# Attention unit loads ahead of the same step's weight pieces, and the context in five transfers to places of its own

### What does this kernel compute?

```python
x = x + xattn(layernorm(x), ctx, ctx)
#  q = x @ Wq + bq; k = ctx @ Wk + bk; v = ctx @ Wv + bv       16 heads of 16
#  heads 0-7:  attention inside segments of 256 tokens
#  heads 8-15: every second token, inside segments of 512 tokens
#  out = (sigmoid(x @ Wg + bg) * attention) @ Wo + bo
x = x + ffn(layernorm(x))
#  base SwiGLU MLP (256 -> 704 -> 256), plus the top 2 of 8 expert MLPs of that shape,
#  weighted by a softmax over the two picked logits
```

### What does the change do?

Two things change. In attention, SyncE issues the loads of unit 2i+h before the two `finish` calls that it has in the same step, where it issued them after. In the front part the context is loaded by five transfers (segments 0, 1, 2-3, 4-5, 6-7) to a place for each of the 8 segments, issued beside the loads of x, each with a semaphore of its own; no load of the context waits for a transpose any more. The places of segments 2 to 7 lie where attention later has prob, pT and what follows. TensorE's loop over the segments in the front part is written out, as each segment has another place.

```diff
-        ctx_s = [sb(f"ctx_s{h}", [P, 2 * D]) for h in range(2)]
+        ctx0 = sb("ctx0", [P, 2, 2 * D])
...
+        ctx2 = Zone(zone.at, zone.end).sb("ctx2", [P, NSEG - 2, 2 * D])
...
-        ld_c = [sem(f"ld_c{h}") for h in range(2)]
+        ld_c = [sem(f"ld_c{n}") for n in range(5)]
...
-            def load_ctx(s, h):
-                sp.dma_start(ctx_s[h][:, :], ctx_seg[s]).then_inc(ld_c[h], 16)
+            def load_ctx(s, n, done):
+
+                dst = ctx0[:, s:s + n, :] if s < 2 else ctx2[:, s - 2:s - 2 + n, :]
+                sp.dma_start(dst, ctx_seg[s:s + n].rearrange("s p d -> p s d")).then_inc(done, 16)
...
             for h in range(2):
                 sp.dma_start(x_all[:, h, :], x_seg[h]).then_inc(ld_x[h], 16)
-                load_ctx(h, h)
+                load_ctx(h, 1, ld_c[h])
             load_x(2, ld_x2)
+            load_ctx(2, 2, ld_c[2])
...
             sp.wait_ge(ld_w, 16 * WEIGHT_LOADS)
             load_x(4, ld_x3)
+            load_ctx(4, 2, ld_c[3])
             sp.wait_ge(ld_x3, at(ld_x3, 16))
             load_x(6, ld_x3)
+            load_ctx(6, 2, ld_c[4])
             sp.wait_ge(consts, 1)
             load_raw(0)
             load_raw(1)
             for i in range(1, NSEG // 2):
                 for h in range(2):
-                    sp.wait_ge(ld_c[h], 16 * i)
-                    sp.wait_ge(ct_ps, at(ct_ps, 2 * i + (h - 1)))
-                    load_ctx(2 * i + h, h)
                     store_qk(i - 1, h)
                     finish(2 * i + h - 2)
...
             for i in range(1, UNITS // 2):
-                for n in range(2):
-                    finish(FRONT_CHUNKS + 4 * i + n - 4)
-                sp.wait_ge(s_ps, at(s_ps, 16 * i - 8))
-                load_unit(2 * i, 0)
-                for n in range(2):
-                    finish(FRONT_CHUNKS + 4 * i + n - 2)
-                sp.wait_ge(s_ps, at(s_ps, 16 * i))
-                load_unit(2 * i + 1, 1)
+                for h in range(2):
+                    sp.wait_ge(s_ps, at(s_ps, 16 * i + 8 * h - 8))
+                    load_unit(2 * i + h, h)
+                    for n in range(2):
+                        finish(FRONT_CHUNKS + 4 * i + 2 * h + n - 4)
...
-            def input_tiles(s, h, n):
+            def input_tiles(s, h):
...
-                pe.wait_ge(ld_c[h], 16 * n)
+                pe.wait_ge(ld_c[s if s < 2 else s // 2 + 1], 16)
...
-            with pe.Fori(0, NSEG // 2 - 1) as i:
-                for h in range(2):
-                    input_tiles(2 * i + (h + 1), 1 - h, i + (h + 1))
-                    projections(2 * i + h, h)
-            input_tiles(NSEG - 1, 1, NSEG // 2)
-            projections(NSEG - 2, 0)
-            projections(NSEG - 1, 1)
+            for s in range(NSEG):
+                if s + 1 < NSEG:
+                    input_tiles(s + 1, (s + 1) % 2)
+                projections(s, s % 2)
```

More of the change, by code:

```diff
@@ L882, in input_tiles @@
                 transposes(bank[0], xn[h]).then_inc(xt_ps, 1)
-                pe.wait_ge(ld_c[h], 16 * n)
+                pe.wait_ge(ld_c[s if s < 2 else s // 2 + 1], 16)
                 pe.wait_ge(ct_ev, at(ct_ev, s))
-                transposes(bank[1], ctx_s[h][:, :].rearrange("p (a d) -> p a d", a=2)).then_inc(ct_ps, 1)
+                ctx = ctx0[:, s, :] if s < 2 else ctx2[:, s - 2, :]
+                transposes(bank[1], ctx.rearrange("p (a d) -> p a d", a=2)).then_inc(ct_ps, 1)
             def project(s, bk, w, src, done, free):
@@ L908, in projections @@
                 last.then_inc(v_ps, 1)
-            input_tiles(0, 0, 1)
+            input_tiles(0, 0)
             pe.wait_ge(ld_w, 16 * WEIGHT_LOADS)
-            with pe.Fori(0, NSEG // 2 - 1) as i:
-                for h in range(2):
-                    input_tiles(2 * i + (h + 1), 1 - h, i + (h + 1))
-                    projections(2 * i + h, h)
-            input_tiles(NSEG - 1, 1, NSEG // 2)
-            projections(NSEG - 2, 0)
-            projections(NSEG - 1, 1)
+            for s in range(NSEG):
+                if s + 1 < NSEG:
+                    input_tiles(s + 1, (s + 1) % 2)
+                projections(s, s % 2)
             def scores(g, h, hp, n):
```

### What does the profiler show before the change?

How to read it: one execution, slowest core, us unless ns; L and a number is a source line. 1 busy time by engine, 2 the same in 40 slices (tenths; PEclk the granted TensorE clock), 3 DMA queues, 4 the chain that set the end, 5 groups by cost and what they waited for, 6 DMA issues and landing times.

```text
span 813.4 us, 14629 instructions
## 1 busy us (share of the span) xinstructions
PE 652.3 (80%) x4061; PEld 597.1 (73%) x4062; DVE 374.2 (46%) x860; ACT 322.0 (40%) x853; POOL 252.8 (31%) x212
## 2 busy tenths in 40 slices
PE   4888755776555677575799999999999999999994
PEld 3666644665444566463488999999999999999993
DVE  4542634443334444355468998433333333333331
ACT  2433834554444554431354333333333333333331
POOL 5543222212122221134333222213333432433322
PEclk9989878887777887796899999999999999999998
DMA  7769985344566434579666554265746376462211
GB/s 231 234 214 273 309 223 147 97 125 109 164 155 158 110 128 119 122 272 342 214 217 211 184 195 175 72 247 189 229 125 239 47 249 218 117 199 39 39 27 20
DMA packets 73873, 137.93 MB, mean 170 GB/s; under 512 B 8720, under 2 KB 44304, under 8 KB 73840
## 3 DMA queue, kind: packets, MB, share of 16 engines
q1 hardware_dynamic: 63568, 125.72, 48.6%
q0 software_dynamic: 7488, 10.23, 7.2%
q10 hardware_dynamic: 2784, 1.59, 0.8%
HBM read 82.46 MB, written 55.05 MB: 169 GB/s over the span
## 4 chain that ended last, share of the span: by engine, by line
PE 61%; DMA 10%; SPq 9%; DVE 9%; issue 5%; POOL 3%; ACT 2%; ACTq 1%; POOLq 0%; DVEq 0%
PE bank L1033 9%; PE bank L1034 8%; PE bank L1035 8%; PE bank L946 8%; DMA k_st<-qk_tab 5%; PE bank L1061 5%; PE bank L1064 4%; PE bank L1045 4%; SPq L380 4%; PE bank L1063 4%; POOL hl L553 3%; PE bank L935 3%; PE bank L892 3%; PE bank L926 3%; SPq L377 2%
## 5 line engine op out<-in xcount | busy, mean ns | idle before, releaser
L553 POOL TENSOR_TENSOR hl<-raw,hl 128x768 fp32r<-128x768 f32 x54 | 98.5, 1824 | 308.0 <-DVE hl L1306 168.0
L1528 DVE TENSOR_TENSOR act<-sg,bank 128x384 f32<-128x384 f32 x110 | 57.2, 520 | 173.3 <-PE bank L1035 152.5
L730 ACT ACTIVATE prob<-bank,nmax 128x256 f32<-128x256 f32 x192 | 88.3, 473 | 101.1 <-DVE nmax L1290 100.0
L789 ACT ACTIVATE sg<-bank 128x384 f32<-128x384 f32 x110 | 51.1, 464 | 170.8 <-PE bank L1035 170.8
L926 PE MATMUL bank<-k_st,q_st 128*128 128x512 f32 x96 | 39.8, 502 | 94.4 <-DMA k_st<-qk_tab 93.5
L645 POOL DMA_INDIRECT out<-ye,toki x39 | 61.8, 1585 | 164.9 <-ACT ye L810 120.1
L1290 DVE TENSOR_REDUCE nmax<-bank 128x2 f32<-128x512 f32 x96 | 61.7, 684 | 100.8 <-PE bank L926 100.8
L1033 PE MATMUL bank<-ring,xjh 128*128 x312 | 104.1, 334 | 3.3 <-issue 3.0
L1061 PE MATMUL bank<-ring,act_h 128*128 (+1 forms) x330 | 102.2, 310 | 5.1 <-DVE y_s L1553 3.9
L946 PE MATMUL bank<-pT,vpad 128*128 128x256 f32 x384 | 105.5, 425 | 0.0
L1035 PE MATMUL bank<-ring,xjh 128*128 x312 | 100.6, 323 | 0.0
(11 more groups left out here) (170 smaller groups left out, 1230.6 us busy)
## 6 DMA issues: line engine op xcount, KB each, us to landing
split_tab<-hl SPq DMA_DIRECT2D x36, 704.0 KB, 3.8
ring<-split_tab SPq DMA_DIRECT2D x36, 704.0 KB
raw<-L_ffn_exp_wgu SPq DMA_DIRECT2D x32, 352.0 KB, 4.7
split_tab<-hl SPq DMA_DIRECT2D x9, 768.0 KB, 3.9
ring<-split_tab SPq DMA_DIRECT2D x9, 768.0 KB
q_st<-qk_tab SPq DMA_DIRECT2D x48, 128.0 KB, 3.8
k_st<-qk_tab SPq DMA_DIRECT2D x96, 64.0 KB, 3.9
ring<-split_tab SPq DMA_DIRECT2D x9, 640.0 KB
```

The costliest lines, as they stand in the source:

```text
L553: pool.tensor_tensor(hl[r][:, 1, :], raw[r][:, :], hl[r][:, 0, :].bitcast(F32), ALU.subtract).then_inc(lo_rdy, 1)
L730: last = sc.activation(prob[r][:, qb, k, :], view(bank[2 * r + qb], 2, SEG)[:, k, :], ACT.Exp, bias=nmax[r][:, qb, k:k + 1], accum_out=rsu ...
```

### What were the times without the change?

| what | value |
|---|---|
| time, median of 3 runs | 817.82 us (812.42 to 818.01) |
| profiled execution, its own time | 815.18 us |
| its span | 813.4 us |
| TensorE matmul busy | 652.3 us (80%) |
| VectorE / ScalarE / GpSimd busy | 374.2 / 322.0 / 252.8 us |
| TensorE idle before L926, until k_st landed | 93.5 us |
| SPq issues of k_st and q_st loads | 96 of 64 KB, 48 of 128 KB |
| median from issue to landing, k_st / q_st | 3.9 / 3.8 us |

### Did it help?

Change in run time: -14.9%.

| | before | after |
|---|---|---|
| time, median of 4 runs each | 817.41 us | 695.24 us |
| all runs of it | 812.42 to 818.01 us | 692.42 to 695.87 us |
| ratio | | 0.851 (95% interval 0.8469 to 0.8551) |
| span of the profiled execution | 813.4 us | 689.7 us |
| TensorE matmul busy | 652.3 us (80%) | 621.9 us (90%) |

The kernel is 122 us faster by the medians. The profiled execution of the changed kernel is the fastest of its four (692.42 us). The two profiled spans differ by 123.7 us, and four moments in the two traces show where they come from: the first score matmul, the first output projection, the first matmul of the MLPs, and the end.

The account below looks back on a forecast made before the run. It took TensorE in attention to be bound by the next unit's loads. Savings of 90 us in nine units, about 7 at the first load and 8 in the front part gave 818 - 105 = 713 us, range 692 to 742.

Parts of the forecast that it names:

- That the wait goes away, and the slow restart behind it: In attention: with loads issued one unit earlier, TensorE's 9.25 us idle and the slow restart at mean clock 0.78 go.
- 14.2 us per unit, so 90 us saved in nine units: In attention: four head pairs take 13.1 us, transfers hold it a little above, 14.2 against 24.15 us; nine units save 90 us.
- The first load in the new order, that of unit 2, meets the ring load and saves about 7 us: At the start of attention: the first reordered load still meets the big transfers to the MLPs' weight buffer, saving about 7 us.
- A net 8 us in the front part: Front part: three context landings of about 5 us go, early context bytes delay weights and first pieces; net gain 8 us.
- three landings of about 5 us: Front part: three context landings on the chain, about 5 us as the one at 27.13 us, go away.
- The MLPs keep their length: In the MLPs after attention: the change leaves their time as it was, with no saving counted.
- The way to the other side: Attention: pieces behind 12 loads come late, period stays near 24 us, crowded start adds delay: 826 us; chance of slower 0.01.

### Why was the prediction right in its direction and short in its size?

I forecast 818 - 105 = 713 us; the kernel takes 695.24 us.

**The main cause** of the 122 us is the moment at which an attention unit's q and k loads are issued. Before, SyncE's fixed order put them behind the odd weight piece, whose low part is ready only about when the unit before has run its last scores, so TensorE stood idle for about 9.4 us in each of ten units (93.5 us in all) and then restarted at a lower clock. With the loads issued ahead of the two pieces they go out 12.2 us before their use, and the idle time is gone. With this reordering alone the kernel took 704.9 us, 111 us less than before; issuing the same loads a unit later in the new order, with both parts of the change in place, brought the kernel back up to 765.69 us (one run). The rest is the context: its five early transfers alone gave 11 us (805.11 us).

**That the wait goes away, and the slow restart behind it**: right. Of the 24.15 us of a unit, 9.4 us were idle, and 24.15 - 12.46 - 9.4 leaves 2.3 us. Most of that is the restart: in the unit that begins at 166.72 us, the second score pair came 4.97 us after the first at a granted clock of 0.61, where it comes 3.05 us after it now. The mean clock of 0.78, by which I had named the restart, also holds the idle time. The granted clock of this stretch rose from 0.78 to 0.99, so nearly all of it now runs at the higher of TensorE's two levels, 2.4 GHz, and not at 1.2 GHz. The Trainium skill, "TensorE: Matmul & The Clock Gate", Part 1, says that the gate sets the array's clock by how busy it has lately been; the trace agrees, with the first score pair after an idle of 9.25 us at 1.22 us where later pairs take 0.70 us.

**14.2 us per unit, so 90 us saved in nine units**: this is the step that missed. Nine units took 113.83 us (12.65 on the mean, 12.46 when steady), and saved 103.5 us. It was mis-sized twice. I took four head pairs at the one interval that I had read, 3.28 us, which is 13.1 us; but only the pair at the end of a unit takes that, with the transposes of the row sums in it, and the other three take 3.06 us, which gives the measured 12.46. And I added 1.1 us for the DMA engines, because their share of 0.53 over 24.15 us, 12.8 us per unit, looked like work that has to fit. It was no floor: with a share of 0.97 TensorE had no idle time, and with a copy of 704 KB more per unit the share read 1.08 at 313 GB/s, a unit took 12.82 us on the mean, and the kernel 696.09 us. The Trainium skill, "Perfetto Trace Analysis", section "Identifying the Most-Contended Engine", advises judging DMA by its throughput against the memory's peak and not by occupancy, which 16 engines make misleading; these runs agree, with shares of 0.97 and 1.08 for units of 12.65 and 12.82 us.

**The first load in the new order, that of unit 2, meets the ring load and saves about 7 us**: right in kind. From the first scores to those of unit 2 it took 34.5 us before and 28.7 us after, 5.8 us less in place of 7, and 4.2 us of idle stayed because that load needed 8.59 us to land.

**A net 8 us in the front part**: right in size (9.2 us in the two traces, 11 us by the medians with the context part alone), but partly by luck, as what I took off was not what came off. I had set three landings of about 5 us against the delay by the early bytes. TensorE's three idle waits for the context (2.97, 3.42 and 3.89 us, 10.3 in all) went away, and with them slow matmuls behind each, so that it ended its last projection 13.0 us earlier (68.37 in place of 81.38 us). The early bytes cost some 2 us at most: TensorE's second group of transposes, which waits for the last of the weights (bo_b), began between 15.47 and 16.10 us in the four traces with early context, against 14.00 and 15.13 us in the two without. The larger loss was a wait that I had not counted: SyncE issues the loads of unit 0 only behind a piece that is stored at 60.71 us, and TensorE, now early, stood idle for 4.62 us until they landed. How much of the gain is the written-out loop was not tried alone.

**The MLPs keep their length**: right to 0.7 us. The middle part got 2.6 us shorter in the two traces, which I had not counted. It is not the change: with the extra copy added to the changed kernel the same part took 46.3 us, as it did before.

**The way to the other side**, that the pieces would come late behind 12 loads and hold TensorE, did not happen: in one unit of the changed kernel the even piece's store is ready at about 170.4 us and waits for the queue until 171.65 us, 1.3 us, and from unit 2's first scores to the last ones of attention TensorE waits for nothing.

The sum was 105 us, and the two profiled spans differ by 123.7 us, 18.7 us more: 13.5 us are the unit's time, 1.8 us the last unit, 1.2 us the front part, 2.6 us the middle part and 0.7 us the MLPs, less 1.2 us at the load of unit 2 (rounded). By the medians it was 122 us.

### What carries over to other kernels?

When one queue issues all transfers in a fixed order, ask of each wait in it what stands behind it. Here a load whose buffer had been free for a whole unit stood behind a store that is ready only late in the unit, and putting it ahead of that store gave 111 us. Look again once the stall is gone: here the end of the front part came to wait for the loads of unit 0, 4.62 us, which the same queue issues behind a piece. For the time of a stage once its stall is gone, read the steady interval of every step of a period, not of one. And don't turn a DMA share into a floor: it moved from 0.97 to 1.08 with one more copy while the bounding engine slowed by 0.17 us in 12.65.

### What did the runs show of the hardware?

The DMA share of 16 engines read 0.97 at 261 GB/s and 1.08 at 313 GB/s, over one and the same length of 112.75 us; I had expected a share near 1 to be the end of what the engines can do. Where their ceiling lies these runs do not show. The landing time of a small load depends on what was issued just ahead of it: k_st loads of 64 KB landed in 2.5 us in the median where they were issued a unit late, after a pause of the queue of some 10 us; in 3.9 us in the kernel before, right behind a piece's store of 704 KB and the load of another; in 4.7 us in the kernel with one more copy of 704 KB per unit; and in 8.59 us on the chain right behind the six ring transfers. How TensorE starts again goes with the idle time before it in these traces. Behind 9.79 us of idle (in the kernel before) the second score pair comes 4.97 us after the first, at a granted clock of 0.61. Behind 4.22 us it comes after 4.73 us, at 0.64; behind 3.33 us (in the kernel with one more copy) after 4.77 us, at 0.64; behind 1.94 us (in the kernel with the new order alone) after 3.08 us, at 1.00. In a steady unit it is 3.05 us.
